# The second of two chained layer norms takes its deviation from the first one's variance

**Trace summary.** One profiled execution on the slowest core, in us unless ns is written; L12 is line 12 of the kernel. 1 busy time (PEld: TensorE's weight loads), 2 busy tenths in 40 slices (PEclk: granted clock), 3 DMA queues, 4 the chain that ended last, 5 costly groups with the idle time before them and its releaser, 6 DMA issues. The chain is left out here.

```text
span 647.6 us, 11534 instructions
## 1 busy us (share of the span) xinstructions
PE 574.6 (89%) x4405; PEld 423.4 (65%) x4405; DVE 362.2 (56%) x989; ACT 226.8 (35%) x537; POOL 175.9 (27%) x229
## 2 busy tenths in 40 slices
PE   2298979999999999999999999999999899896580
PEld 2274557776767788757667787767677678685230
DVE  1126377676457754794486565854776646434230
ACT  2101455423156532231474423322754221540130
POOL 5003455412246203123263131133452300100112
PEclk9577989999999999999999999999999999998686
DMA  9480120000000010030100100101910029403100
GB/s 242 102 274 1 37 74 3 2 1 1 21 19 2 2 37 1 9 105 1 39 1 3 37 1 2 39 1 39 348 44 1 3 62 365 169 2 126 61 3 6
DMA packets 23225, 36.94 MB, mean 57 GB/s; under 512 B 2598, under 2 KB 18696, under 8 KB 23167
## 3 DMA queue, kind: packets, MB, share of 16 engines
q1 hardware_dynamic: 20418, 34.19, 16.9%
q10 hardware_dynamic: 1774, 1.49, 0.7%
q0 software_dynamic: 976, 0.47, 0.5%
HBM read 30.99 MB, written 5.59 MB: 56 GB/s over the span
## 5 line engine op out<-in xcount | busy, mean ns | idle before, releaser
L838 PE MATMUL ps<-a2T,glu_area 128*128 128x296 f32 x352 | 89.3, 414 | 2.8 <-ACT a2T L1017 2.8
L838 PEld LDWEIGHTS ps<-a2T,glu_area 128*128 128x128 f32 x352 | 66.3, 190 | 23.0 <-issue 3.0
L861 PE MATMUL ps<-a2T,gate_area 128*128 128x296 f32 x256 | 72.3, 422 | 1.9 <-ACT a2T L1014 1.9
L871 PE MATMUL ps<-gate_area,hid 128*128 128x256 f32 (+1 forms) x320 | 73.1, 383 | 0.0
L1214 POOL TENSOR_TENSOR mix<-mix,share 128x592 f32<-128x592 f32 x32 | 40.1, 1254 | 106.9 <-DVE share L1420 106.9
L871 PEld LDWEIGHTS ps<-gate_area,hid 128*128 128x128 f32 (+1 forms) x320 | 57.1, 182 | 11.5
L1190 POOL TENSOR_SCALAR var_eps<-mv 128x3 f32<-128x3 f32 (+1 forms) x32 | 7.6, 238 | 207.0 <-DVE mv L1338 207.0
L733 PE MATMUL ps<-front,hid 128*128 128x256 f32 (+1 forms) x240 | 56.0, 390 | 0.8 <-issue 0.7
L861 PEld LDWEIGHTS ps<-a2T,gate_area 128*128 128x128 f32 x256 | 45.6, 190 | 16.7 <-issue 5.4
L850 PE MATMUL ps<-glu_area,hid 128*128 128x256 f32 (+1 forms) x240 | 54.4, 379 | 0.0
L733 PEld LDWEIGHTS ps<-front,hid 128*128 128x128 f32 (+1 forms) x240 | 44.1, 187 | 11.1 <-issue 2.5
(11 more groups left out here) (183 smaller groups left out, 932.2 us busy)
## 6 DMA issues: line engine op xcount, KB each, us to landing
front<-in_x SPq DMA_DIRECT2D x11, 576.0 KB, 5.6
front<-in_L_ffn_exp_wi SPq DMA_DIRECT2D x3, 1024.0 KB, 11.0
front<-in_L_ffn_exp_wo SPq DMA_DIRECT2D x3, 1024.0 KB, 12.6
mix<-in_L_ffn_exp_wi SPq DMA_DIRECT2D x3, 1024.0 KB, 10.0
mix<-in_L_ffn_exp_wo SPq DMA_DIRECT2D x3, 1024.0 KB, 12.4
glu_area<-in_L_attn_w SPq DMA_DIRECT2D x3, 640.0 KB, 7.2
token_rows<-y SPq DMA_DIRECT2D x3, 528.0 KB, 3.1
gate_area<-in_L_ffn_gate_wi SPq DMA_DIRECT2D x1, 1024.0 KB, 9.6
```

The lines of the kernel that those rows point to most:

```text
L838: mm = pe.matmul(bank(kind, g, i)[:, 0:HALF], w[:, k, :], a2T[:, k, n * HALF:(n + 1) * HALF], start=(k == 0), stop=(k == DM - 1))
L861: mm = pe.matmul(bank("gate", g, i)[:, 0:HALF], gwi_s[:, k, f * P:(f + 1) * P], yT[:, k, n * HALF:(n + 1) * HALF], start=(k == 0), stop=(k ...
L871: mm = pe.matmul(bank("logit", g, t)[0:n, 0:D], hidT[:, f, a:a + n], gwo_s[:, f, :], start=(f == 0), stop=(f == FT - 1))
```

**Timings so far.**

- time, median of 3 runs: 649.39 us (649.0 to 649.86)
- the profiled execution: 649.55 us, span 647.6 us
- TensorE matmuls (PE) busy: 574.6 us, 89% of the span
- TensorE weight loads (PEld) busy: 423.4 us, 65%
- VectorE (DVE) busy: 362.2 us, 56%, 989 instructions
- ScalarE (ACT) busy: 226.8 us, 35%
- GpSimd (POOL) busy: 175.9 us, 27%, 229 instructions

**Reference program.**

```python
def _layernorm(x, axis=-1, eps=1e-05):
    m = jnp.mean(x, axis=axis, keepdims=True)
    v = jnp.var(x, axis=axis, keepdims=True)
    return (x - m) / jnp.sqrt(v + eps)
...
    def layernorm(x, g, b):
        mu = jnp.mean(x, axis=-1, keepdims=True)
        var = jnp.mean(jnp.square(x - mu), axis=-1, keepdims=True)
        return (x - mu) * jax.lax.rsqrt(var + EPS) * g + b
...
        h = x + attention(layernorm(x, ln1_g, ln1_b), wq, wk, wv, wo)
        out = h + ffn(layernorm(h, ln2_g, ln2_b), w1, w2, w3)
...
    h = _L0_tok_ref(x, L0_tok_W, L0_tok_b, L0_tok_cls_token, L0_tok_pos_enc)
    h = h + _L0_attn_ref(_layernorm(h, axis=-1), ...)
    h = h + _L0_ffn_ref(_layernorm(h, axis=-1), ...)
```

**Modification.** The first norm's rows have a mean of zero and the variance v / (v + eps), where v is the variance of `h0`. So the second norm's result is (h0 - mean) times (v (1 + eps) + eps²)^-0.5. The kernel now takes both deviations from the one variance of `h0`: GpSimd makes both in one function, the second norm's first. `z` is made from `h0`, no longer from `u`, and ahead of `u`. The statistics of `u` are gone, and `u` is made later: in the head after the five rotations, in the unit stage at steps 6 and 9.

```diff
+            def front_deviations(g, b):
+                nonlocal deviations
+                own = slice(BATCHES[b][0], BATCHES[b][-1] + 1)
+                pool.wait_ge(var_ready[2], g * 2 + b + 1)
+                pool.tensor_scalar(var_eps[:, 3, own], mv[:, 2, own, 1], 1.0 + EPS, EPS * EPS, ALU.mult, ALU.add).then_inc(pool_step, 1)
+                pool.tensor_scalar(var_eps[:, 2, own], mv[:, 2, own, 1], EPS, None, ALU.add).then_inc(pool_step, 1)
+                deviations += 2
+                pool.wait_ge(pool_step, deviations)
+                for which in (3, 2):
+                    pool.tensor_tensor(rstd[:, which, own], var_eps[:, which, own], minus_half[:, own], ALU.pow).then_inc(rstd_ready[which], 1)
...
             for b in range(2):
-                for which in (2, 3):
-                    inverse_deviation(which, 0, b)
+                front_deviations(0, b)
...
                 if fresh:
-                    for which in (2, 3):
-                        for b in range(2):
-                            inverse_deviation(which, f, b)
+                    for b in range(2):
+                        front_deviations(f, b)
...
-            def second_statistics(g, b):
-                settle()
-                statistics(3, g, b, u[g % 2])
-
             def second_normal(g, b):
-                normal(3, g, b, z, u[g % 2], z1_ready)
+                normal(3, g, b, z, h0[g % 2], z1_ready)
...
                 if fresh and i in (3, 4):
-                    front_normal(f, i - 3)
+                    second_normal(f, i - 3)
...
-                if fresh and i in (6, 8):
-                    second_statistics(f, (i - 6) // 2)
+                if fresh and i in (6, 9):
+                    front_normal(f, (i - 6) // 3)
...
-                if fresh and i in (9, 10):
-                    second_normal(f, i - 9)
...
             front_statistics(0, 0)
-            front_normal(0, 0)
             embed(0, 3)
-            second_statistics(0, 0)
             second_normal(0, 0)
             embed(0, 4)
             front_statistics(0, 1)
-            front_normal(0, 1)
-            second_statistics(0, 1)
             second_normal(0, 1)
             for t in range(NT):
                 rotate(0, t)
+            for b in range(2):
+                front_normal(0, b)
             take_pixels(1, 0)
```

More of the change, by code:

```diff
@@ L506, in build @@
         xp_ready = sem("xp_ready")
-        var_ready = [sem(f"var_ready{k}") for k in range(4)]
+        var_ready = [sem(f"var_ready{k}") for k in range(3)]
         pool_step = sem("pool_step")
@@ L1344, in normal @@
                     n = TILES[t][1]
-                    ins = dve.tensor_scalar(dst[0:n, t, 0:D], src[0:n, t, :], mv[0:n, which, t, 0:1], rstd[0:n, which, t:t + 1], ALU.subtract, ALU.mult)
+                    ins = dve.tensor_scalar(dst[0:n, t, 0:D], src[0:n, t, :], mv[0:n, min(which, 2), t, 0:1], rstd[0:n, which, t:t + 1], ALU.subtract, ALU.mult)
                     if ready is not None:
```

**Effect.** Faster: a run takes 1.0% less time than it did.

The kernel after the change takes 643.27 us (median of 6 runs, 642.72 to 643.92), the kernel before 649.62 us (6 runs, 648.57 to 651.32). The ratio is 0.9896, with a 95% interval of 0.9878 to 0.9914: by it 6.75 us less, between 5.6 and 7.9. The two medians lie 6.35 us apart.

What follows compares the result with a forecast made beforehand. TensorE was taken as nearly always busy in the unit stages, and as standing for the second norm's z in the head. Terms: 2.8 + 2.3 + 0.3 = 5.4 us, 649.4 to 644.0 us, range 641.8 to 646.8.

Steps and rivals of the forecast that it cites:

- the head's two terms: First group's head: 2.8 us from TensorE's wait for z going, 2.3 us from no clock fall after it.
- TensorE's wait of 2.81 us before the first turns: Head: z, hanging on the first statistics alone, stands at 51.7, before the embeddings end, so this wait goes; 2.8 us.
- one addition later: Head, GpSimd: one more addition of about 0.24 us ahead of its power puts the rstd at 50.6.
- the half clock behind the wait: Head: without the wait TensorE's clock does not fall; 1.8 us on projections, about 0.5 on turns and their waits.
- The 0.3 us for the units: Three unit stages: at most 2.6 us of the removed statistics per unit lies on a path; 0.3 us counted.
- the moved first norm: Head: five normals of about 0.35 us fall into 7.61 us in which VectorE stands before the first score; free.
- The feared way to slower: Three units: VectorE stands for GpSimd at step 3, costing TensorE some 3 us each, giving 653; slower got 0.04.

**Why the prediction held in its total, and where a term of it did not.**

The main cause of the 6.75 us (by the ratio of the times; 6.35 by the medians): in the first group's head two strands of work, equally long, both hung on the second norm's own statistics, and the change shortened both. One is TensorE's wait for z and the half clock behind it, the other VectorE's two norms of the second batch, ahead of the first rotation. Both end at the turn of the first rotated tile, which came 12.35 us after the last embedding before the change and 6.76 after. Measured to the first score's reduction, the head went from 27.39 to 21.81 us, 5.58 us less, and with the head alone changed the kernel took 644.54 us against 651.33, so most of the gain lies there. Two waits of 1.31 us for z in units 1 and 2, partly replaced by others, brought another 1.3 to 1.4.

- The forecast was 5.4 us less, 644.0 us; 643.27 was measured. The total was near, its terms less so, and in part that was luck: the head's two terms count only TensorE's strand, and they could come true only because the change also shortened a second strand, which the prediction does not mention.
- That TensorE's wait of 2.81 us before the first turns would go: it went. The deviation came one addition later, as forecast, and z stood at 51.17 + 1.06 = 52.23 us, 0.47 us before the embeddings ended.
- That the half clock behind the wait would go, worth 2.3 us: it went, but the step failed as it was put, as a gain that hangs on TensorE's wait alone. The turns and projections do run faster (0.82 + 5.39 us where it was 1.51 + 7.72; from the first turn to that of tile 3 it is 6.56 us instead of 9.16, so 2.6 us on TensorE's strand). But with TensorE kept busy by unused matmuls through both waits of the old head, at a granted clock of 1.00 throughout, the head became only 0.66 us shorter, and the kernel took 651.71 us against 650.34, no gain. Half clock or not, the first rotated tile of the old head was turned 12.3 us after the embeddings, because VectorE rotates only behind both norms of the second batch and GpSimd finishes the rotation.
- What the prediction left out stood in its place: the second batch of the norms. After the embeddings, from the addition of the last tile to the first rotation, VectorE took 6.28 us before (55.41 to 61.69) and 3.62 after (52.74 to 56.36), 2.66 us less, and the first batch let go of it 3.2 us sooner. Neither strand's shortening is worth much without the other: the old chains with TensorE kept busy gain 0.66 us; the short chain with a wait of 3.08 us for TensorE put back gains 1.30 of the 5.58 in its trace, and nothing by its times (650.18 us; where the longer of those executions lost the rest is open).
- The 0.3 us for the units was too small by some 1.1 us. TensorE's waits for z added up to 5.4 us in three, 2.81 of them in the head; the other 2.6 were counted as nearly off the path. They were on it, 1.31 us in unit 1 and as much in unit 2, and a part of each came back as a wait of 0.84 us for ScalarE, which was next: 2.02 us from the first turn to the first projection where it was 2.71, 0.69 gained in each.
- That the moved first norm is free: so it was. VectorE stood 7.61 us before the first score's reduction, and still 4.99 with the five tiles' scaling put there, although that took 2.69 us where five times 0.35 was counted.
- The feared way to slower, VectorE standing for GpSimd's deviations in the units, did not come: in unit 1 GpSimd had both deviations of the first batch at 262.2 us, and VectorE began z at 264.40 without a wait. VectorE waited for these deviations before z only twice in the whole execution, 0.60 and 1.42 us, both in the head.
- The removed load as such counts for nothing: with the same statistics put back on VectorE behind everything that anyone waits for, it was as busy as before (362.9 us), and the kernel took 643.31 us, as without them.

The Trainium skill (Perfetto Trace Analysis, Optimization Strategies) says that where the matmul engine is idle for other engines, those that block the critical path are to be worked on. This case agrees: filling TensorE's idle time with unused matmuls gave 0.66 us of the head, shortening the chain of VectorE and GpSimd that it waited for gave 5.58.

**What to carry to other kernels.**

Before adding the cost of a slow clock to a wait, look at what ends next on the other engines: here the half clock ran beside a VectorE chain that ended as late, and lifting it alone gave 0.66 us where its rows promised 2.6. Where a norm follows a norm, the second one's statistics can be had from the first's, so the result which others wait for can be made first and the other one in idle time; how much each of the two, fewer statistics and the new order, gives by itself no run here separates. A row of total waits with its count and its longest tells how much is left besides the known one; go and see where the rest lies before calling it off the path.

**What the runs showed of the hardware that was not expected.**

The half clock followed some waits and not others of the same length. The 44 matmuls of the last unit stage stood 1.95 us for ScalarE in the profiles before and after the change, and ran at full clock (11.20 us, granted clock 1.00 before); with the units alone changed (granted clock 0.87), and with TensorE kept busy through both waits of the old head, the same matmuls behind the same wait took 12.89 us. That is two of the eight profiles of this case; what decides it is not shown.

VectorE and GpSimd were both slower where they worked at the same time. In the timeline after the change, GpSimd's sum for the rotation of the last tile, in the head beside VectorE's five scalings of the first norm, and in the first unit stage with VectorE idle:

```profile
66.05 2.34 POOL L1211 TENSOR_TENSOR front<-front 80x512 f32<-80x512 f32 x1 [0.88 <-DVE front L1407]
...
163.03 1.26 POOL L1211 TENSOR_TENSOR front<-front 80x512 f32<-80x512 f32 x1 [3.47 <-DVE front L1407]
```

In the kernel before, the same sum in the head took 1.98 us beside two copies of VectorE. The scalings took 2.69 us for five in the head, and 1.05 us for three in unit 1 with GpSimd idle. The Trainium skill (Perfetto Trace Analysis, Optimizing Scalar/DVE Operations) says that the two engines share a read port to SBUF. 2.34 us against 1.26 agrees with that; that the port is the cause no run here shows, and nothing waited for it.
